# The scan's diagonal part in 32x32 tiles of TensorE, written straight into token rows

### What does this kernel compute?

```python
# L = 1024 tokens, D_INNER = 256 = 32 heads x 8, D_STATE = 128, CHUNK = 32, batch 4
def _ssd_chunked(X, A, B, C, chunk):           # X = x * dt, A = A * dt
    ...
    A_cs = jnp.cumsum(A, axis=-1)
    L = jnp.exp(_segsum(A))                    # 32x32 per head and chunk, lower triangle
    Y_diag = jnp.einsum('bclhn,bcshn,bhcls,bcshp->bclhp', C, B, L, X)
    decay_states = jnp.exp(A_cs[..., -1:] - A_cs)
    states = jnp.einsum('bclhn,bhcl,bclhp->bchpn', B, decay_states, X)
    ...                                        # states carried over the chunks
    Y_off = jnp.einsum('bclhn,bchpn,bhcl->bclhp', C, states, jnp.exp(A_cs))
    return (Y_diag + Y_off).reshape(b, l, h, p)
# around it: layernorm and modulation, in_proj, conv of 4 taps, silu; behind it: layernorm of y,
# gate by silu(z), out_proj, residual; then attention of 16 heads x 8 and 8 experts (top 2), d = 128
```

### What does the change do?

The diagonal part of a head and a block is a product of its own: the 32x32 decays of that block against `x_dt` of its 32 tokens and the head's 8 columns, written to the block's own partitions (token rows) and the head's columns. There are 128 of them per tile in place of 32. `x_pad`, its four GpSimd products per tile and its memset, the copy `y_block` and the 16 placing products are gone. The PSUM result alternates between the two halves of bank 3, so the diagonal part waits for the sum of y of two tiles before rather than one. `x_dt` is now read by TensorE: GpSimd waits for the diagonal part of two tiles before it writes it. The first expert weight `w1`, which lay in `x_pad`'s memory, gets its own.

```diff
@@ -201,9 +200,7 @@
     x_dt = sb("x_dt", [P, 2, DI])
     x_ds = sb("x_ds", [P, 2, DI])
     x_to = keep["x_to"]
-    x_pad = keep["x_pad"]
     seg, mix = keep["seg_mix"][:, 0, :, :], keep["seg_mix"][:, 1, :, :]
-    y_block = sb("y_block", [P, NB, NH // NB, HP])
     state = sb("state", [P, DI])
     y_off = sb("y_off", [P, DI])
     y_in = sb("y_in", [P, DI])
@@ -510,7 +504,7 @@
         def copy_rows(i):
             act.wait_ge(turned_ready, i + 1)
 
-            wait(act, xpad_ready, i - 1)
+            wait(act, xdt_ready, i - 1)
             wait(act, mix_ready, 2 * (i - 1))
             wait(act, product_ready, i - 1)
             nc.scalar.copy(rows[:, i % 2, :, :], bank[:, 7, :].rearrange("p (k s) -> p k s", k=4))
@@ -523,13 +517,6 @@
                 wait(act, mix_ready, n + 1 - RING)
                 A(seg[:, n % RING, :], bank[:, 4 + f, :], ACT.Exp).then_inc(seg_ready, 1)
             return half
-
-        def copy_y(i):
-            act.wait_ge(ydiag_ready, 2 * (i + 1))
-            wait(act, ytoken_ready, i)
-            nc.scalar.copy(y_block[:].rearrange("p i q c -> p q i c"),
-                           bank[:, 3, 0:DI].rearrange("p (q i c) -> p q i c", i=NB, c=HP)).then_inc(yblock_copied, 1)
-
 
         def rstd_of_y(v):
             act.wait_ge(ymean_ready, v + 1)
@@ -612,11 +599,10 @@
                    (-28.1, silus)],
             tails=[(26.6, rstd_of_y), (29.3, scale_y), (32.5, copy_gT), (37.0, rstd_of_x1), (43.4, rms_of_h2),
                    (48.0, scale_h2), (50.2, copy_n2T), (53.6, first_part), (56.2, copy_v), (59.1, second_part)],
-            tiles=[(-17.6, copy_rows), (-5.7, exponential(0)), (-0.2, exponential(1)), (6.1, copy_y)])
+            tiles=[(-17.6, copy_rows), (-5.7, exponential(0)), (-0.2, exponential(1))])
 
     def gpsimd(pool):
         POOL = nc.gpsimd
-        POOL.memset(x_pad[:], 0.0)
         POOL.memset(x_to[:], 0.0).then_inc(pads_zeroed, 1)
         POOL.memset(keep["v"][:], 1.0).then_inc(ones_set, 1)
         pool.wait_ge(pads_zeroed, 1)
@@ -628,17 +614,11 @@
             pool.wait_ge(rows_ready, i + 1)
             bank_taken(pool, 1, "sums", i // G)
             pool.wait_ge(dta_ready, i // G + 1)
+            wait(pool, ydiag_ready, 2 * (i - 1))
             POOL.tensor_tensor(as_heads(x_dt[:, s, :]), x_rows, spread(dt[:, of, heads], HP),
                                ALU.mult).then_inc(xdt_ready, 1)
 
             pool.wait_ge(xdt_ready, i + 1)
-            wait(pool, ydiag_ready, 2 * (i - 1))
-            for k in range(NB):
-                own = slice(k * BL, (k + 1) * BL)
-                last = POOL.tensor_tensor(x_pad[own, s, :, k * HP:(k + 1) * HP],
-                                          x_rows[own], spread(dt[own, of, heads], HP), ALU.mult)
-            last.then_inc(xpad_ready, 1)
-            pool.wait_ge(xpad_ready, i + 1)
             wait(pool, product_ready, i - 1)
             POOL.tensor_tensor(as_heads(x_ds[:, s, :]), as_heads(x_dt[:, s, :]),
                                spread(decays[:, of, TO_END, heads], HP), ALU.mult).then_inc(xds_ready, 1)
@@ -737,7 +717,7 @@
                 bank_filled(dve, 1, "sums", u - 1)
                 bank_filled(dve, 0, "cs", u - 1)
             dve.wait_ge(ln_ready, u + 1)
-            wait(dve, xpad_ready, G * (u - DECAYS + 1))
+            wait(dve, xdt_ready, G * (u - DECAYS + 1))
             in_dt.settle(dve)
             in_dt.add(V.scalar_tensor_tensor(out=dt[:, of, :], in0=dt_v[:], scalar=0.0, in1=dt_ln[:],
                                              op0=ALU.max, op1=ALU.add))
@@ -847,11 +827,11 @@
             V.tensor_tensor(y_off[:], y_off[:], y_in[:], ALU.add).then_inc(yoff_joined, 1)
 
         def add_y(i):
-            dve.wait_ge(ytoken_ready, i + 1)
+            dve.wait_ge(ydiag_ready, 2 * (i + 1))
             dve.wait_ge(yoff_joined, i + 1)
             if i >= G:
                 bank_filled(dve, 0, "g", i // G - 1)
-            V.tensor_tensor(y[:, i % G, :], y_off[:], bank[:, 3, DI:2 * DI], ALU.add).then_inc(y_ready, 1)
+            V.tensor_tensor(y[:, i % G, :], y_off[:], bank[:, 3, i % 2 * DI:(i % 2 + 1) * DI], ALU.add).then_inc(y_ready, 1)
             dve.wait_ge(y_ready, i + 1)
             V.bn_stats(stats_y[:, i % G, :], y[:, i % G, :]).then_inc(ystat_ready, 1)
 
@@ -1041,29 +1021,21 @@
         def diagonal(f):
             def half(i):
 
-                n = 2 * i + f
+                n, s, to = 2 * i + f, i % 2, i % 2 * DI
                 pe.wait_ge(mix_ready, n + 1)
                 if f == 0:
-                    pe.wait_ge(xpad_ready, i + 1)
-                    wait(pe, y_ready, i)
-                for q in range(QH):
-                    for j in range(NB):
-                        head, at = (2 * j + f) * QH + q, (j * QH + q) * BL
-                        last = MM(bank[j * BL:(j + 1) * BL, 3, (f * QH + q) * BH:(f * QH + q + 1) * BH],
-                                  mix[:, n % RING, at:at + BL], x_pad[:, i % 2, head, :], start=True, stop=True)
+                    pe.wait_ge(xdt_ready, i + 1)
+                    wait(pe, y_ready, i - 1)
+                for at in range(HALF):
+                    head = (2 * (at // QH) + f) * QH + at % QH
+                    of_head = slice(head * HP, (head + 1) * HP)
+                    for k in range(NB):
+                        own = slice(k * BL, (k + 1) * BL)
+                        last = MM(bank[own, 3, to + of_head.start:to + of_head.stop],
+                                  mix[own, n % RING, at * BL:(at + 1) * BL], x_dt[own, s, of_head],
+                                  start=True, stop=True)
                 last.then_inc(ydiag_ready, 1)
             return half
-
-        def place_tokens(i):
-
-            pe.wait_ge(yblock_copied, i + 1)
-            for j in range(NB):
-                for k in range(NB):
-                    last = MM(bank[k * BL:(k + 1) * BL, 3, DI + j * DI // NB:DI + (j + 1) * DI // NB],
-                              ident[:, j * BL:(j + 1) * BL], y_block[:, k, :, :].rearrange("p q c -> p (q c)"),
-                              start=True, stop=True)
-            last.then_inc(ytoken_ready, 1)
-
 
         def turn_g(v):
 
@@ -1126,7 +1098,7 @@
         for k in banks:
             for semaphore, value in {
                 0: ((bank_read[0], len(number[0])),), 1: ((bank_read[1], len(number[1])),),
-                2: ((state_ready, NT), (rows_ready, NT)), 3: ((y_ready, NT), (yblock_copied, NT)),
+                2: ((state_ready, NT), (rows_ready, NT)), 3: ((y_ready, NT),),
                 4: ((seg_ready, 2 * NT),), 5: ((seg_ready, 2 * NT),), 6: ((yoff_decayed, NT),), 7: ((rows_ready, NT),),
             }[k]:
                 engine.wait_ge(semaphore, value)
@@ -1190,7 +1162,7 @@
     silu, hidden = silu_hidden[:, 0, :, :], silu_hidden[:, 1, :, :].rearrange("p n (k s) -> p n k s", k=KB)
     acc_result = keep["x_all"][:].rearrange("p (k t b) d -> p k t b d", k=2, t=STEPS)
     acc, result = acc_result[:, 0, :, :, :], acc_result[:, 1, :, :, :]
-    w1 = keep["x_pad"][:].rearrange("p a h c -> p (a h c)").rearrange("p (e f) -> p e f", e=NE)
+    w1 = sb("w1", [P, NE, FF])
     w3 = keep["xc"][:].rearrange("p a n s -> p (a n s)").rearrange("p (e f) -> p e f", e=NE)
     w2 = keep["x_to"][:].rearrange("p a n c -> p (a n c)").rearrange("p (e k f) -> p e k f", e=NE, k=KB)
     wo = sb("wo", [P, D])
@@ -1339,7 +1311,7 @@
 
     small_loads = [(wo[:], w["wo_T"]), (rms2_col[:], w["ln2_col"]), (router[:], w["gate_w_T"]),
                    (expert_no[:], w["expert_no"].partition_broadcast(P))]
-    expert_loads = [(w1, w["w1_T"]), (w3, w["w3_T"]), (w2, w["w2_T"])]
+    expert_loads = [(w1[:], w["w1_T"]), (w3, w["w3_T"]), (w2, w["w2_T"])]
     EXPERTS_LOADED = 16 * len(small_loads + expert_loads)
 
     def sync(sp):
@@ -1760,7 +1732,6 @@
             "seg_mix": sb("seg_mix", [P, 2, RING, NH * BL // 2]),
             "xc": sb("xc", [P, 2, 4, G * P]),
             "x_to": sb("x_to", [P, 2, NB, DI]),
-            "x_pad": sb("x_pad", [P, 2, NH, NB * HP]),
         }
         scratch = {
             "q": nc.dram_tensor("q_stack", (AH, AD, STACK, OWN), BF16, kind="Internal").ap(),
```

More of the change, by code:

```diff
@@ L98, in state_space_and_qkv @@
     GH = G * NH
-    BH = NB * HP
     HALF = NH // 2
@@ L273, in state_space_and_qkv @@
     xds_ready = sem("xds_ready")
-    xpad_ready = sem("xpad_ready")
     xto_ready = sem("xto_ready")
@@ L279, in state_space_and_qkv @@
     ydiag_ready = sem("ydiag_ready")
-    yblock_copied = sem("yblock_copied")
-    ytoken_ready = sem("ytoken_ready")
     yoff_ready = sem("yoff_ready")
@@ L1120, in tensor @@
             tiles=[(-25.4, turn), (-13.1, difference(0)), (-6.5, difference(1)), (-1.7, use_state), (0.7, diagonal(0)),
-                   (2.0, diagonal(1)), (6.1, place_tokens)],
+                   (2.0, diagonal(1))],
             early=[(at, lambda n: early(pe, n)) for at in EARLY_AT])
```

### What does the profiler show before the change?

How to read it: one execution, slowest core, us unless ns; L and a number is a source line. 1 busy time by engine, 2 the same in 40 slices (tenths; PEclk the granted TensorE clock), 3 DMA queues, 4 the chain that set the end, 5 groups by cost and what they waited for, 6 DMA issues and landing times.

```text
span 290.1 us, 6538 instructions; the slowest of 8 cores (287.9 to 290.1 us)
## 1 busy us (share of the span) xinstructions
PE 230.1 (79%) x2512; PEld 146.6 (51%) x2512; DVE 228.6 (79%) x545; ACT 161.5 (56%) x293; POOL 61.9 (21%) x88
## 2 busy tenths in 40 slices
PE   1877799398878777736453799999999899999994
PEld 1555456285665454403130444444444437989993
DVE  2497897989998887799989889898898823458554
ACT  4464587138838753512310378989889795646210
POOL 9002518806561877400000000000000000000000
PEclk9975879859997999975775599999999999999998
DMA  5947210001001625110425760000000000000000
GB/s 106 242 112 125 49 12 5 2 0 17 3 0 34 160 55 136 49 32 24 108 68 122 207 240 2 3 3 0 2 2 0 2 2 0 2 1 1 20 0 18
DMA packets 26643, 14.28 MB, mean 49 GB/s; under 512 B 13332, under 2 KB 25236, under 8 KB 26228
## 3 DMA queue, kind: packets, MB, share of 16 engines
q1 hardware_dynamic: 26612, 13.86, 19.4%
HBM read 11.04 MB, written 3.60 MB: 50 GB/s over the span
## 4 chain that ended last, share of the span: by engine, by line
PE 37%; DVE 18%; issue 17%; POOL 17%; ACT 6%; DMA 2%; SPq 1%; DVEq 0%; POOLq 0%; ACTq 0%
PE bank L1465 9%; PE bank L1452 8%; DVE row_max L1603 8%; POOL x_pad L638 7%; POOL x_to L648 5%; PE bank L1435 5%; PE bank L1481 4%; PE bank L1385 4%; DVE row_max L1607 2%; POOL x_dt L631 2%; DMA w_in<-in_in_proj_T 2%; ACT seg_mix L1552 2%; POOL x_ds L643 2%; DVE conv L781 2%; PE bank L1393 1%
## 5 line engine op out<-in xcount | busy, mean ns | idle before, releaser
L1552 ACT ACTIVATE seg_mix<-bank 128x1024 f32<-128x1024 f32 x64 | 62.5, 1026 | 24.9 <-PE bank L1435 24.6
L1607 DVE TENSOR_REDUCE row_max<-bank 128x1 f32<-128x512 f32 (+1 forms) x72 | 45.8, 683 | 3.6 <-PE bank L1385 3.3
L1385 PE MATMUL bank<-k,q 64*128 64x512 bf16 (+1 forms) x160 | 35.3, 397 | 13.9 <-DVE row_max L1603 13.1
L1452 PE MATMUL bank<-seg_mix,v 128*32 128x256 f32 x512 | 34.6, 388 | 0.0
L1603 DVE TENSOR_REDUCE row_max<-bank 128x2 f32<-128x1024 f32 (+1 forms) x28 | 32.4, 1216 | 0.4 <-PE bank L1385 0.4
L1435 PE MATMUL bank<-q,k 64*128 64x256 bf16 x256 | 28.1, 282 | 1.1 <-ACT seg_mix L1552 0.7
L781 DVE SCALAR_TENSOR_TENSOR conv<-pre,conv_w,conv 128x256 f32<-128x256 f32 x48 | 24.0, 559 | 1.0 <-ACT conv L486 1.0
L1686 DVE TENSOR_TENSOR seg_rhs<-seg_rhs,bank 128x512 f32<-128x512 f32 x16 | 11.0, 687 | 16.6 <-ACT seg_rhs L1537 15.3
L1385 PEld LDWEIGHTS bank<-k,q 64*128 64x128 bf16 x160 | 10.1, 103 | 26.9 <-DVE row_max L1603 19.9
L1537 ACT ACTIVATE seg_rhs<-bank 128x512 f32<-128x512 f32 x16 | 9.6, 597 | 23.5 <-PE bank L1465 23.4
L638 POOL TENSOR_TENSOR x_pad<-rows,dt 32x256 f32<-32x256 f32 x32 | 21.5, 673 | 2.0
(11 more groups left out here) (205 smaller groups left out, 447.9 us busy)
## 6 DMA issues: line engine op xcount, KB each, us to landing
k<-k_stack SPq DMA_DIRECT2D x3, 512.0 KB, 4.9
q<-q_stack SPq DMA_DIRECT2D x4, 256.0 KB, 5.3
x_pad<-in_w_T SPq DMA_DIRECT2D x1, 1024.0 KB, 7.4
xc<-in_w_T SPq DMA_DIRECT2D x1, 1024.0 KB, 11.0
x_to<-in_w_T SPq DMA_DIRECT2D x1, 1024.0 KB, 12.9
seg_rhs<-in_neg_delta SPq DMA_DIRECT2D x4, 192.0 KB
k_stack<-qk_part SPq DMA_DIRECT2D x4, 192.0 KB, 2.1
x_all<-in_u_own SPq DMA_DIRECT2D x1, 512.0 KB, 6.5
```

What stands on the lines that cost most here:

```text
L1385: last = MM(bank[:, bank_of[entry] + beside, i * (end - begin):(i + 1) * (end - begin)], q[half_rows(odd), pair, queries(of, slice(t * P, ...
L1452: last = MM(bank[32 * h:32 * h + 32, 6, 0:COLS], v_pad[:, kt, u % QUADS * HEADS + h, :], probs[:, n % RING, slot_of(h), :], start=(kt == 0 ...
L1552: A(probs[:, n % RING, :, :].rearrange("p h s -> p (h s)"), bank[:, 2 * (n % 2):2 * (n % 2) + 2, :].rearrange("p k s -> p (k s)"), ACT.Exp ...
L1607: V.tensor_reduce(row_max[:, of, r, t * HEADS + heads.start:t * HEADS + heads.stop:heads.step], frm.rearrange("p (h s) -> p h s", h=len(he ...
```

### How fast was the old version?

| | |
|---|---|
| time, median of 3 runs | 292.43 us (292.34 to 294.11) |
| profiled execution: span of the slowest core | 290.1 us (8 cores: 287.9 to 290.1) |
| mean granted TensorE clock, cores 0 to 7 | 0.884 to 0.901 |
| busy PE / weight loads / DVE / ACT / POOL | 230.1 / 146.6 / 228.6 / 161.5 / 61.9 us |
| TensorE matmul instructions | 2512 |
| chain that ended last | PE 37%, DVE 18%, issue 17%, POOL 17%, ACT 6% |
| diagonal product L1052 | 512 records, 128x32 by 32 columns, 42.5 to 119.7 us |

### What was expected?

The chain through GpSimd's inputs of each tile was taken to bound the scan, VectorE nearly full beside it. Per tile -2.7 GpSimd, -0.4 ScalarE, +1.6 TensorE gave -1.5 us; over two or three tiles, 292.4 - 3.6 = 288.8 us, range 284.5 to 294.0.

### Faster or slower?

Slower: a run takes 10.6% more time than it did.

The kernel after takes 323.52 us (median of 4 runs, 323.26 to 324.52) against 292.78 us of the kernel before (median of 4 runs): 30.7 us more, a ratio of 1.106 with a 95% interval of 1.103 to 1.109. It is slower. The profiled execution has a span of 321.2 us on its slowest core; its mean granted TensorE clock is 0.838 there.

What follows compares the result with a forecast made beforehand.

Steps and rivals of the forecast that it cites:

- The price of a record: TensorE's diagonal part: 256 records per tile at 11.9 ns each take 3.0 us, 2.3 us more than the 64 before.
- Which tiles pay: Scan: net -1.5 us per tile on the path, counted for the last two or three tiles only, 3.0 to 4.5 us.
- The gain of GpSimd: Scan: four padded products of 673 ns per tile removed, 2.7 us of GpSimd off the path per tile.
- The bound of 5.0 us by VectorE's idle time: Between 100 and 123 us VectorE is busy 17.97 of 23 us, so at most 5.0 us of waiting can be regained.
- The strongest way to slower: Diagonal part: a 32x32 record costs 24 ns, net +1.6 us per tile, three tiles, about 297 us; slower by over 1%: 0.16.

### Why was the prediction wrong?

The main cause of the 30.7 us is the number of TensorE instructions in the diagonal part, 256 records a tile instead of 64, and the largest part of it that the trace shows is TensorE standing still inside these long runs, 20.3 us on the chain that ended last. With the new kernel's form, waits and removals kept and only the records brought back to 64 a tile, of 32 columns each (four heads then share the decays of one, and the others' are left out), it took 289.9 us. With the old kernel's products issued four times, 256 records in the old form, it took 323.4 us.

**The price of a record (failed).** The prediction took 11.9 ns a record from 64 records in 0.76 us and multiplied by 256: 3.0 us a tile. While they run the records are about as cheap as that. In after 175 in a row took 1.66 us, 8.6 ns apart without the last one's own 0.17 us; the old 64, counted in the same way, were 9.0 ns apart. In the last tile, at a granted clock of 0.50, they were 14.1 ns apart. But 256 records a tile don't run through. In after 2048 records took 23.5 us of busy time and 20.4 us of idle time right before them, 43.9 us, or 21 ns a record. The old diagonal part and the placing took 12.4 us busy and 4.9 us idle right before them, 17.3 us. The difference is 26.6 us of the 30.7 us measured. What is left over is not added up here: TensorE's other work grew too, see the clock below, and GpSimd's part was taken off.

**What the rate left out: the loads of code.** The idle time stands inside the runs of records, as ten gaps of 0.4 to 3.3 us in eight tiles. A 16 KB load of instructions began 0.2 to 2.0 us before each of them, and TensorE went on 2.3 to 3.7 us after the load's start: 1.3 to 1.5 us behind the end of the load's packet in all ten. A load holds 256 instructions (2560 more instructions came with 10 more loads), that is 128 records with their weight loads, which at 8.6 ns are used up in 1.1 us. Counted along the program the gaps are one, two or three times 256 instructions apart, less 1 to 14 that the records don't count. With the old products issued four times the first two gaps stand behind the same counts, 676 and 1177, though the second is 32 records earlier in its tile's diagonal part. 64 records a tile are half a load, and the old kernel's run of them hardly stalled (0.7 us idle in all, behind VectorE). The steps show it: with 64, 128 and 256 records a tile in the new form it took 289.9, 293.2 (one run) and 323.5 us, so the first doubling cost 3.3 us and the second 30 us. With the records spread the idle time fell from 20.4 to 7.1 us and the kernel from 323.5 to 314.25 us. The Trainium skill, "Runtime: NRT & Kernel Launch", section "Instruction fetch mechanics", states that code is refilled in blocks of 16 KiB, 256 instructions; the trace agrees, with 10 more loads for 2560 more instructions. The same section calls the cost of crossing a block mostly hidden; in these runs of short records it was 0.4 to 3.3 us, and the measurement decides. That each gap is a load's is read from the trace and from the spread variant; no run took the loads away and kept the records.

**Which tiles pay (failed).** The prediction netted GpSimd's gain against TensorE's cost, per tile, on the last two or three tiles only. It didn't ask what the cost does to the order of the engines. The diagonal part came onto the chain that ended last in all eight tiles: TensorE has 65% of the chain, where it had 37%. The scan's stretch went from 89 to 119 us and VectorE's idle time in it from 11 to 49 us. A cost on the stream that becomes the bottleneck is paid in every tile.

**The gain of GpSimd (right in kind, too large).** 2.7 us a tile was to come off the path in two or three tiles. With the padded products alone left out of the old kernel it gained 2.5 us in all (289.85 against 292.39 us), for 21.5 us of GpSimd's time. The chain had GpSimd at 17%, but the next streams were close behind it; the chain then had TensorE with 49% and VectorE with 28%. The copy and the placing added nothing that can be seen: all removals together, at equal records, gave 2.4 us. So even a free quadrupling of the records would have given about 290 us, an estimate from the 289.9 us at 64 records a tile.

**The bound of 5.0 us by VectorE's idle time (held as a bound, not as a fixed sum).** The prediction let no more be won than VectorE waited between 100 and 123 us. No variant gained more than 2.5 us. But VectorE's own work wasn't fixed, as the last section shows.

**The strongest way to slower (the rate met by luck, the mechanism another).** The prediction named a record at 24 ns, by its weight load or issue, and 21 ns came. But a record did not become slow: they were 8.6 ns apart at the full clock, and the rest is standstill between runs of them. The cost was put on three tiles with the gain of GpSimd still taken off, 297 us; it was paid in eight, with little to take off.

**The clock.** In the scan's stretch the granted clock is 0.76 in after and was 0.90 before, a mixture of the two levels, 2.4 and 1.2 GHz. TensorE's other work in that stretch took 92.2 - 23.5 = 68.7 us busy against 70.1 - 12.4 = 57.7 us, so after has some 11 us more of busy time for the same products, not all of it on the path. The loss doesn't need it: with the old products issued four times a core whose clock in the scan was 0.95 took 310.7 us where the same core took 289.7 us before, 21 us more. But a lower clock goes with more of it: the slowest core of that execution, at 0.86, took 318.6 us. How much of after's own 30.7 us is the clock's stays open; no run held it at the level of before.

### What carries over to other kernels?

Count the TensorE instructions of a burst before pricing them: a rate read from a short burst holds only until its code is used up. Here the step from 256 to 512 instructions a tile cost 30 us, and the step from 128 to 256 cost 3. Where a long burst can't be avoided, spread it among longer instructions: that took 9 us off here. Prefer fewer records over smaller ones. Narrow products save little: records of 8 columns started 8.6 ns apart and records of 32 columns 8.9 ns; and where precision allows, one bf16 record for two of fp32 (the lower halves left out) took 31.8 us off. Work taken from an engine with 17% of the chain is worth only the distance to the next stream, so leave that work out alone, or read the other streams' idle time, before counting it.

### What did the runs show of the hardware that was not expected?

Eight columns are hardly cheaper than thirty-two. With one head's decays used for four, 64 records of 32 columns ran as (TensorE's timeline):

```profile
115.07 0.75 PE L1034 MATMUL bank<-x_dt,seg_mix 32*32 32x32 f32 x64
```

Without the last record's own 191 ns that is a record in 8.9 ns (0.56 us by 63), against 8.6 ns for 8 columns in after. The Trainium skill, "TensorEngine Tiling (Array Packing)", section "Instruction Overhead", says that a matmul of one column has the same latency as one of 60; the trace agrees in kind, in the spacing of records as above and in their own time, 171 ns in the median for 8 columns and 191 ns for 32.

How long a load of code takes depends on the other transfers. The packet of 16 KB took from 0.9 us, with the queues empty, to 2.3 us beside other packets, and TensorE went on 1.3 to 1.5 us after it in all ten gaps of after (times by steps of 0.1 us). So the longest gaps, 3.3 us, stand where other transfers ran. This is read from one trace.

VectorE was busy for less time when GpSimd had less to do. With the padded products alone left out, its groups (line, form, count, busy us, mean ns, idle) read:

```profile
L773 DVE SCALAR_TENSOR_TENSOR conv<-pre,conv_w,conv 128x256 f32<-128x256 f32 x48 | 21.9, 515 | 3.1 <-ACT conv L485 3.1
...
L819 DVE TENSOR_TENSOR seg_mix<-seg_mix,cb_block 128x512 f32<-128x512 f32 x16 | 10.8, 701 | 2.8 <-issue 1.5
```

Before, the same two groups were 24.0 us at a mean of 559 ns, and 12.0 us at 772 ns. VectorE's busy time in the whole execution fell from 228.6 to 221.7 us, with 545 instructions both times. It is not every group: the product of `bank` and `decays`, with one operand in PSUM, stayed at 414 and 412 ns, and the sum of `y_off` and `y_in` went up, from 706 to 834 ns. The Trainium skill, "SBUF — State Buffer", section "SBUF: two separate sides", names a port pair that VectorE and GpSimd share as the only one on the engines' side that causes contention; the trace agrees in kind, and no run here separates the port from other reasons.
